# A graph-network layer on one core: eleven node pairs instead of ten beside the edge loop, and another semaphore ahead of the last pairs

**Profiler page.** The page is one execution under the profiler, slowest core; times in us unless marked ns, Lnnn a source line. Parts: engine busy times, 40 slices in busy tenths (PEclk is TensorE's granted clock), DMA queues, the critical chain, the costliest instruction groups (busy, mean ns, idle before and its releaser), DMA issues.

```text
span 1956.7 us, 47361 instructions
## 1 busy us (share of the span) xinstructions
PE 1449.6 (74%) x7534; PEld 815.1 (42%) x7534; DVE 1396.7 (71%) x8054; ACT 1089.3 (56%) x4813; POOL 1443.4 (74%) x1530
## 2 busy tenths in 40 slices
PE   1578888568777778778778777777777877777775
PEld 1244555334433334444444444434444444444443
DVE  7567777478777777777777776777776776776564
ACT  5235554257666666657656666656656656653331
POOL 7777777777777777777777777777777777777760
PEclk6689999789999999989899999999999999998997
DMA  6622222622222222222222222222222222222210
GB/s 187 141 49 58 59 59 53 44 55 61 56 55 61 55 55 61 56 61 60 55 61 60 55 61 57 56 64 55 55 60 55 55 65 61 55 60 54 59 42 14
DMA packets 178395, 119.60 MB, mean 61 GB/s; under 512 B 41182, under 2 KB 152151, under 8 KB 178071
## 3 DMA queue, kind: packets, MB, share of 16 engines
q0 software_dynamic: 48320, 49.53, 14.5%
q1 hardware_dynamic: 129607, 66.48, 12.9%
q10 hardware_dynamic: 144, 0.63, 0.1%
HBM read 106.69 MB, written 6.40 MB: 58 GB/s over the span
## 4 chain that ended last, share of the span: by engine, by line
POOL 49%; issue 20%; SPq 11%; PE 10%; ACT 4%; DVE 3%; DMA 2%; POOLq 0%; DVEq 0%
POOL hrow L541 48%; SPq L449 7%; PE agg L1201 2%; SPq L445 2%; PE l L1137 2%; PE l L1183 1%; ACT node_in L661 1%; PE l L1193 1%; SPq L427 1%; DMA arow<-in_edge_attr_dram 1%; ACT h L666 1%; PE agg L1210 1%; SPq L375 1%; ACT h L625 1%; PE tb L1127 1%
## 5 line engine op out<-in xcount | busy, mean ns | idle before, releaser
L541 POOL DMA_INDIRECT hrow<-h_tab,src_tab x1452 | 1379.8, 950 | 442.6 <-issue 441.7
L916 DVE TENSOR_SCALAR onehot<-iota,dst_tab,rstd 128x64 f32<-128x64 f32 x1564 | 375.1, 336 | 0.7 <-issue 0.7
L652 ACT ACTIVATE h<-l,w 128x512 f32<-128x512 f32 x196 | 134.5, 686 | 404.0 <-PE l L1193 367.0
L618 ACT ACTIVATE xcol<-node_in 64x1 f32 x3456 | 346.2, 185 | 6.8
L1137 PE MATMUL l<-h,w 128*128 128x512 f32 x392 | 222.0, 648 | 159.5 <-ACT h L666 159.5
L1168 PE MATMUL ta<-ident,hrow 128*128 128x128 f32 x746 | 129.3, 298 | 181.2 <-DMA hrow<-h_tab,src_tab 148.5
L894 DVE RECIPROCAL st<-st 128x8 f32<-128x8 f32 (+1 forms) x198 | 40.3, 204 | 280.7 <-ACT st L334 279.1
L1201 PE MATMUL agg<-onehot,cen 128*64 128x64 f32 x3128 | 227.0, 227 | 9.5 <-DVE onehot L916 9.5
L1183 PE MATMUL l<-xT,w 128*128 128x512 f32 x392 | 230.0, 673 | 0.0
L1217 PE MATMUL l<-h,w 128*128 128x512 f32 x392 | 221.8, 648 | 0.3 <-ACT h L652 0.3
L1168 PEld LDWEIGHTS ta<-ident,hrow 128*128 128x128 f32 x746 | 92.0, 149 | 306.7 <-DMA hrow<-h_tab,src_tab 219.1
(11 more groups left out here) (188 smaller groups left out, 1712.8 us busy)
## 6 DMA issues: line engine op xcount, KB each, us to landing
arow<-in_edge_attr_dram SPq DMA_DIRECT2D x195, 256.0 KB
own<-h_tab SPq DMA_DIRECT2D x2304, 0.2 KB
hrow<-h_tab,src_tab POOLq DMA_INDIRECT x1452
node_in<-zeros SPq DMA_DIRECT2D x1, 3328.0 KB, 24.6
xn<-in_x_dram SPq DMA_DIRECT2D x3, 1024.0 KB, 11.0
h_tab<-hn SPq DMA_DIRECT2D x3, 1024.0 KB
out_dram<-natf SPq DMA_DIRECT2D x10, 256.0 KB
nat<-in_src_dram SPq DMA_DIRECT2D x1, 768.0 KB
```

The lines of the kernel that those rows point to most:

```text
L541: pool.indirect_dma_start(out=to, out_offset=None, in_=table, in_offset=bass.IndirectOffsetOnAxis(ap=indices(j)[0:n, :], axis=0)).then_inc ...
L618: act.activation(xcol[LISTS[y][1] * H:(LISTS[y][1] + 1) * H, x, p:p + 1], node_in[H:P, bass.ds(col_rows[p - p0], 1)], ACT.Copy)
L916: last = nc.vector.tensor_scalar(onehot[:, j, q, :], iota[:, :], dst_tab[:, bass.ds(i * CPG - CPG + q // 2, 1), q % 2:q % 2 + 1], rstd[:, ...
```

**Starting point.**

- time, median of 3 runs: 1961.7 us (1960.68 to 1961.89)
- the profiled execution's own time: 1958.49 us
- its span in the profile: 1956.7 us
- chain that ended last: GpSimd 49% (L541 alone 48%), "issue" 20%, SyncE's queue 11%, TensorE 10%, ScalarE 4%, VectorE 3%
- busy over the span: TensorE 74%, GpSimd 74%, VectorE 71%, ScalarE 56%
- last gather landed: 1898.98 us
- first and last matmul of the last pairs: 1924.27 us, 1945.3 us
- last store issued (L491): 1948.86 us

**Reference program.**

```python
h = relu(layernorm(x))                                   # 12500 x 64
msg = mlp1(concat([h[src], edge_attr], axis=1))          # 200000 edges
agg = segment_sum(msg, dst, 12500)                       # dst is sorted
y = mlp2(concat([h, agg, u[0] for every node], axis=1))  # 12500 nodes
return x + h + y
# an mlp: three layers of 64 with relu, a layernorm, and a last linear layer
```

**Modification.**

`STARTS` gets an eleventh entry and its ninth and tenth move one and two iterations ahead; `EARLY` is its length, so `last_nodes` holds pairs 11 and 12 alone. I2 is 179: the tail of the list was 148, 156, 166, 175, 184 and is 148, 156, 166, 174, 182, 190. The eight steps of the eleventh pair so fall on iterations 190 to 197, the last that there are. Ahead of the last pairs TensorE waits for all additions on `s_add`; `s_sums` is gone.

```diff
-    STARTS = [I1 + (PLAIN + q) * LOOP + SHIFT for q in range(LOOPED)] + [I2 - 31, I2 - 23, I2 - 13, I2 - 4, I2 + 5]
+    STARTS = [I1 + (PLAIN + q) * LOOP + SHIFT for q in range(LOOPED)] + [I2 - 31, I2 - 23, I2 - 13, I2 - 5, I2 + 3, I2 + 11]
     EARLY = len(STARTS)
...
-        s_sums = sem("s_sums")
...
                 node_stats(again)
                 for k in range(2):
                     dve.wait_ge(again.out[k], again.outs[k])
-            dve.sem_inc(s_sums, 1)
             node_stats(last_nodes)
...
-            pe.wait_ge(s_sums, 1)
+            pe.wait_ge(s_add, REALC)
             node_products(last_nodes)
```

**Outcome.** The kernel needs nearly the same time, 0.24% less.

The changed kernel takes 1956.4 us (median; 1954.9 to 1957.3) against 1960.5 us (1958.9 to 1962.1) of the kernel before, 14 runs of each. The ratio is 0.9976 with a 95% interval of 0.9969 to 0.9984: faster by 0.24%, or 4.7 us (3.1 to 6.1) of 1960.5 us; the two medians are 4.1 us apart. The profiled execution took 1956.56 us, its span is 1954.7 us.

A forecast was written before the change was run, and what follows sets the result against it. GpSimd's issuing of gathers sets the pace up to the last gather, then a chain of TensorE, ScalarE and VectorE. Sum: -5.3 (pair) + 1.5 (step 5) - 1.5 (semaphore) = -5.3 us, so 1956.4 us, between 1953.8 and 1959.0.

The forecast's parts named there:

- the 0.2% that the prediction expected it to pass: Whole kernel: chances of 0.80 faster by over 0.2%, 0.16 within 0.2%, 0.04 slower by over 0.2%.
- One pair less: Chain behind the last gather: the last pairs finish scaling 4.14 us apart, so one pair less is worth 4.1 us.
- third relu: ScalarE's first-layer relu (0.6 to 0.7 us) ahead of VectorE's awaited square root; without it the first pair comes 1.2 us earlier.
- Step 5: Statistics on VectorE between iterations 195 and 196: 1.9 us, 0.5 us idle to swallow them; last addition some 1.5 us later.
- TensorE starting the last pairs when the additions are done: Semaphore ahead of the last pairs: of VectorE's 2.76 us branch, 0.5 to 2.8 us gained, likeliest 1.5 us.
- a branch of its own: TensorE's, behind its last edge matmul, ending 0.7 us before the last addition; if as long, most of 2.76 us stays.
- Steps 0 to 4: The moved pair's steps beside the last gathers, where engines have idle time: should cost nothing.
- Step 7: Follows the last addition; claimed hidden behind the products of the last pairs.
- the way by which the change was thought most likely to lose: Steps 3 to 5 delay iterations 194 to 196 doubly, TensorE's branch eats the semaphore's gain, clock stays low: about 1963 us.

**Why the prediction was right, and where its terms were off.**

The prediction was 1956.4 us, and that was measured. The main cause is the one that it named: of the three node pairs that ran behind the loop one now runs beside the gathers, and from TensorE's first matmul of these pairs to the last scaling the time fell from 22.53 to 16.94 us. Other profiles gave 23.27 us with three pairs, and 16.63, 17.37 and 17.88 us with two. The measured gain of 0.24% has an interval of 0.16% to 0.31%, which reaches below the 0.2% that the prediction expected it to pass.

- *One pair less, 4.1 us, and 1.2 us because ScalarE has no third relu ahead of a square root: 5.3 us together.* It was 5.59 us. The scaling of the first pair came 12.70 us after TensorE's start instead of 14.33, 1.6 us sooner: VectorE waited 0.37 us for the root, 1.85 us before. The trace of the kernel before gives more than the 1.2 us: the root's input was ready at 1935.70 us and the root began at 1937.23, so 1.5 us were to be had. The pairs behind the first took 4.24 us instead of 8.20, which is 3.96 us for the 4.1.
- *Step 5, the eleventh pair's statistics on VectorE, delays the last addition by 1.5 us.* Mis-sized: 2.09 us. The 1.9 us of work and the 0.5 us of slack were right. Left out was the idle time of VectorE behind step 5, 0.74 us more before the next iteration's first instruction: 0.31 us of reads of its window registers and 0.43 us in which the profile shows no wait. It could have been read beforehand, as in the trace of the kernel before 0.61 to 0.75 us of idle time stand behind nine of its ten step 5s. With step 5 moved behind the last addition, that addition came 22.2 us after the last gather, as in the kernel before (22.35), and the kernel took 0.9959 of the time of before instead of 0.9976.
- *TensorE starting the last pairs when the additions are done, instead of behind VectorE's branch, gains 0.5 to 2.8 us, likeliest 1.5 us, because TensorE has a branch of its own.* It was 1.21 us. With that branch left out, TensorE began 0.04 us after the last addition instead of 1.72 us.
- *Steps 0 to 4, the pair's layers on TensorE and ScalarE beside the last gathers, cost nothing.* Behind the last gather so it was: with step 5 moved, nothing was left of the delay. Whether they cost something ahead of it, one profile of each kernel does not show.
- *Step 7, the eleventh pair's scaling on VectorE behind the last addition, is hidden behind the products of the last pairs.* It was, but only because both parts of the change came together. With the eleventh pair alone and TensorE still waiting behind VectorE's branch, step 7 stood ahead of that branch, TensorE began 4.87 us after the last addition, and the kernel took 0.9987 of the time of before. The new semaphore alone, with ten pairs, gave 0.9995 (0.9986 to 1.0004).

The forecast added up 5.3 us gained by the pair, 1.5 us lost by step 5 and 1.5 us gained by the semaphore to 5.3 us. The two traces have 5.59, 2.09 and 1.21 us for the three, 4.71 us together, and 4.78 us with 0.07 us behind the last scaling; by the times it is 4.7 us with an interval of 3.1 to 6.1.

One condition of the way by which the change was thought most likely to lose was TensorE's clock at its lower level through both pairs. That did not come about. The clock was granted at 0.50 (1.2 GHz, the lower of its two levels) from 1928 to 1934 us and at 1.00 from 1936 us on; before it was 0.50 from 1925 to 1931 us and 1.00 from 1933 us on, about as long after TensorE's start. That the median fell on the forecast to a tenth is chance: the forecast started from 1961.7 us for the kernel before, and its 14 runs give 1960.5 us.

TensorE's branch was recorded at 3.47 us in the changed kernel, VectorE's at 0.06 us and ScalarE's at 0.05 us, with 2.8 us of "issue" behind VectorE's in the kernel before. The Trainium skill, "Runtime: NRT & Kernel Launch", section "Instruction fetch mechanics", says that a taken branch whose target isn't in the fetched window has to fetch the target's page before it goes on. The 1.7 us ahead of TensorE's first matmul that vanished with its branch agree with that, but no run here separates the fetch from the rest of the branch.

**What to carry to other kernels.**

Cost work that is moved off a drain (the stretch behind the last loads, where each step waits for the one before) at the place where it lands: here 2.1 us of 5.6 came back because one part of it stood between two links of the same chain, and behind the last link it cost nothing. Read that cost, with the idle time behind it, from places in the trace of before where the same work already runs. A semaphore raised behind other work of an engine (a branch, a last store's arithmetic) delays its waiter as far as the waiter has no delay of its own: with ten pairs 1.2 to 1.3 us of 2.9 could be had, and with more work added ahead of the semaphore 3.15 us. Wait on the event that is meant. Where times differ by less than run-to-run scatter, measure from a common event (here the last gather's landing) and compare segments, since total spans and chain shares move with what lies before it.

**What the runs showed of the hardware.**

- A branch that skips a long block cost far more than its own record on VectorE: 0.06 us recorded and 2.76 us of idle time behind it in the kernel before, 3.04 us with the eleventh pair and the old semaphore. On TensorE the record holds the time: 3.34 to 3.78 us in the four traces with the new pair or the new semaphore. In the trace of the kernel before TensorE's record is 0.47 us, although its program differs from that of the kernel with the semaphore alone (3.34 us) by one wait; why is open.
- Behind step 5, whose instructions wait for one another, VectorE stood idle before the next iteration's first instruction: 0.74 us behind the eleventh pair's, 0.61 to 0.75 us behind nine of ten in the kernel before, 0.39 and 0.40 us behind the ninth and tenth pair's in the kernel after. Where the iteration ends with the one-hot instructions, as iteration 195 does in the kernel before, the next statistics follow them without a gap (1914.62 us). The register reads are 0.31 us of the 0.74; what the rest is, and why the gap varies, is open.
- The clock behind the last gather was granted at 1.00 in four profiles and at 0.85 and 0.86 in two; in those two the last addition came about 1.7 us later than in their counterparts with the same work.
- In the last pairs the clock was granted at 0.50 first and at 1.00 later: in the kernel after the same two 512-column matmuls took 2.07 us at 1930.7 us and 1.02 us at 1935.6 us.
